# An audio tower block: router probabilities laid out expert by expert for the rank count

## Chip, cores and metric

The kernel runs on one core of a Trainium2 chip. The metric is the device time of one execution in microseconds (us). The times of the kernel before are three runs, and one further execution was recorded by the profiler.

## What is computed

For each of 8 samples the reference keeps the best 525 of 750 tokens (192 features), adds a linear attention of 12 heads, and then adds a feed-forward block with a router: each of 4 experts takes the 262 tokens with its highest probabilities.

```python
h = _L0_tok_ref(x, L0_tok_w, L0_tok_b)                       # top 525 of 750 tokens
h = h + _L0_attn_ref(_layernorm(h), Wq, Wk, Wv, Wo, proj)    # random-feature attention
h = h + _L0_ffn_ref(_layernorm(h), w_router, ...)
# in _L0_ffn_ref:
logits = jnp.einsum('bnc,ec->bne', x, w_router)
probs = jax.nn.softmax(logits, axis=-1)
gate, idx = jax.lax.top_k(jnp.swapaxes(probs, 1, 2), cap)    # per expert, over the tokens
dispatch = jax.nn.one_hot(idx, N, dtype=x.dtype)
...
xg = jnp.einsum('becn,bnd->becd', dispatch, y)               # chosen tokens, masked by expert width
...
attn = jax.nn.softmax(jnp.einsum('bhqd,bhkd->bhqk', q, k) * scale, axis=-1)
z = jnp.einsum('becn,beco->bno', combine, o)
```

## The kernel before

A first part (up to some 150 us) scores all tokens, ranks them and scatters them in rank order to DRAM (`sorted_x`). It holds a rank count of its own, over 750 tokens: line 305, 48 instructions, whose first input `row` is contiguous.

Then come ten rounds, each a block of code for all engines that ends in a barrier (L1346). A round works on three samples at once: pass c loads and normalizes sample c, pass a does the linear attention and the router of sample a, pass b the feed-forward block and its softmax attention of sample b. Eight rounds hold pass b; they begin at about 284, 504, 724, 943, 1161, 1380, 1596 and 1810 us of the profile. The first seven of them hold pass a as well, the last does not. Five of the eight (those from 504 to 1380) are one hardware loop.

Within a round every engine's program is woven from the passes by due times written out by hand (`AT`, `RANKS_AT`, `EARLY`, `PRE`); the order is fixed when the kernel is built. The 525 tokens of a sample lie as 105 partitions x 5 (`TP`, `TT`), token = 5p + t.

The router's path: at the end of pass a VectorE (DVE) computes the probabilities of a partition's 5 tokens for 4 experts (L1240, tile `pr`). SyncE stores them to DRAM (`prob_row`, L571), waits, and loads all 2100 of them into every partition (L574), into the space of `fk_nd`, named `prow` there. The round's code on SyncE ends with a wait for that load. In the next round pass b begins with 20 rank instructions on DVE (L1267), one for each t and expert e: it counts over the 525 tokens how many have a higher probability for expert e than the partition's token t; ties go by a bf16 tile `tie`. From the ranks come `chosen` and `gate` (L1272 to L1279) and the masked rows `ym` (L1282, L1285), which TensorE (PE) transposes and projects to Q, K and V of pass b.

Woven between the ranks stand four instructions of pass a on DVE (L1160: what a projected q or k, halves 0 and 1, leaves over its bf16 part). By the due times the first of them stands behind 15 ranks, the second behind 19, then the third and the fourth, then the last rank. ScalarE (ACT) and DVE alternate on them: L943 and L944 read the projection from PSUM, L1160 subtracts, L947 rounds the rest, and GpSimd (POOL) forms a third part (L1048). The parts of q and k go to DRAM and come back as stacked rows (`away` L529 and `back` L538, on SyncE's queue, in a fixed order), first those of pass a (`work`, to `pq` and `pk`), behind them those of pass b (`gT_w` and `pT`, to `sa` and `sk`). PE starts pass b's scores (L798) when `sa` and `sk` are complete; their maxima are taken on DVE (L1302).

Of the kernel before, what the change touches and what calls it, by code (L numbers as in the profile page):

```python
# [5 lines left out]
F32 = mybir.dt.float32  # L6
# [23 lines left out]
E = 4  # L30
# [120 lines left out]
def tower(nc, x, tok_w, tok_b, wq, wk, wv, wo, projT, wr, gamma, beta, w1T, b1, w2T, b2, out):  # L151
    ctx = ExitStack()
    with ctx:
        def sb(name, shape, dt=F32):
            return ctx.enter_context(nc.sbuf_tensor(name, shape, dt))
# [4 lines left out]
        ps = ctx.enter_context(nc.psum_tensor("ps", [128, 8, 512], F32))  # L160
        sorted_x = nc.dram_tensor("sorted_x", [B * N, C], F32).ap()
        score_row = nc.dram_tensor("score_row", [B, 1, N], F32).ap()
        prob_row = nc.dram_tensor("prob_row", [1, K * E], F32).ap()
        part_d = [nc.dram_tensor(f"part_d{i}", [NPART, C, KP], BF16).ap() for i in range(4)]


# [235 lines left out]
        sh_row = sb("sh_row", [2 * NPART * H, KP], BF16)  # L402

        fk_nd = sb("fk_nd", [128, TT * H * M])
        prow = fk_nd[0:TP, 0:K * E].rearrange("p (k e) -> p k e", e=E)
        fk = fk_nd[0:TP, :].rearrange("p (t f) -> p t f", t=TT)
        nd = fk_nd[:, 0:NG * KP].rearrange("p (g c) -> p g c", g=NG)
        cT = sb("cT", [128, NG, 2 * M])
# [3 lines left out]
        ym = sb("ym", [TP, TT, C + 1])  # L412
        lg = sb("lg", [TP, TT, E])
        lg_s = sb("lg_s", [TP, 4, TT])
        pr = sb("pr", [TP, 3, TT, E])
        unread = sb("unread", [TP, UNREAD, W2C])
        rank2 = sb("rank2", [TP, TT, E])
        chosen = sb("chosen", [TP, E, TT])
# [90 lines left out]
        def one_round(c, a, b, d=None, last=False):  # L509
# [4 lines left out]
            with nc.Block() as block:  # L514
# [5 lines left out]
                def _(sp):  # L520
# [21 lines left out]
                    def pass_a():  # L542
                        yield 0

                        if with_b:
                            sp.wait_ge(q["kept"], 1)
                        sp.dma_start(tok[:, :, :], kept_tokens(a)).then_inc(q["h_in"], 16)
                        yield AT["k0"]
                        away(0, 0, "sq", 2)
                        away(0, 1, "mid", 2)  # L550
                        back(0, 0)
                        away(0, 2, "lo", 2)
                        yield AT["v"]
                        away(1, 0, "sq", 4)
                        back(0, 1)
                        away(1, 1, "mid", 4)
                        back(0, 2)
                        back(1, 0)
                        away(1, 2, "lo", 4)
                        back(1, 1)  # L560
                        back(1, 2)
                        yield AT["shift"]
                        taken(sp, "shift")
                        for i, dst in enumerate((pq, pk)):
                            for k in range(NPART):
                                r = (i * NPART + k) * H
                                sp.dma_start(dst[SK + k:SK + k + 1, :, :],
                                             sh_row[r:r + H, :]).then_inc(q["shift_in"], 16)
                        yield AT["prob"]
                        sp.wait_ge(q["prob"], 1)  # L570
                        sp.dma_start(prob_row.rearrange("a (p t) -> (a p) t", t=TT * E),  # L571
                                     pr[:, 2, :, :].rearrange("p t e -> p (t e)")).then_inc(q["prob_out"], 16)
                        sp.wait_ge(q["prob_out"], 16)
                        sp.dma_start(fk_nd[0:TP, 0:K * E], prob_row.to_broadcast([TP, K * E])).then_inc(  # L574
                            q["prob_in"], 16)
                        yield ATT + len(LATE_B)
                        sp.wait_ge(q["prob_in"], 16)
# [522 lines left out]
                def _(dve):  # L1100
                    n = 0

                    def go(ins):
                        nonlocal n
                        n += 1
                        ins.then_inc(q["chain"], 1)
# [11 lines left out]
                    def place():  # L1118

                        if len(unread_by) >= UNREAD:  # L1120
                            dve.wait_ge(q["chain"], unread_by[-UNREAD])
                        unread_by.append(n + 1)
                        return unread[:, len(unread_by) % UNREAD, :]
# [29 lines left out]
                    def pass_a():  # L1153
# [78 lines left out]
                        if with_b:  # L1232
# [4 lines left out]
                        dve.wait_ge(q["exps"], 1)  # L1237
                        link(dve.tensor_reduce(lg_s[:, 1, :], pr[:, 0, :, :], AX.X, ALU.add))
                        link(dve.reciprocal(lg_s[:, 2, :], lg_s[:, 1, :]))
                        dve.tensor_tensor(pr[:, 2, :, :], pr[:, 0, :, :],  # L1240
                                          lg_s[:, 2, :].unsqueeze(2).to_broadcast([TP, TT, E]),
                                          ALU.mult).then_inc(q["prob"], 1)

# [15 lines left out]
                    def pass_b():  # L1259
# [4 lines left out]
                        for t in range(TT):  # L1264
                            for e in range(E):
                                yield RANKS_AT + SPREAD["ranks"] * (t + e / E)
                                go(dve.scalar_tensor_tensor(out=place().bitcast(BF16)[:, 0:K], in0=prow[:, :, e],  # L1267
                                                            scalar=pr[:, 2, t, e:e + 1], in1=tie[:, t, :],
                                                            op0=ALU.subtract, op1=ALU.is_gt,
                                                            accum_out=rank2[:, t, e:e + 1]))  # L1270
                        settle()
                        link(dve.tensor_scalar(chosen[:, :, :], rank2[:, :, :].rearrange("p t e -> p e t"),  # L1272
                                               float(CAP), None, ALU.is_lt))
                        link(dve.tensor_tensor(gate[:, :, :], chosen[:, :, :],
                                               pr[:, 2, :, :].rearrange("p t e -> p e t"), ALU.mult))

                        for e in range(E - 2, -1, -1):
                            go(dve.tensor_tensor(chosen[:, e, :], chosen[:, e, :], chosen[:, e + 1, :], ALU.add))
# [101 lines left out]
```

## Time and profile before

| | |
|---|---|
| median of 3 runs | 1977.71 us (1975.48 to 1982.4) |
| profiled execution: its own time | 1994.69 us |
| profiled execution: span from first to last instruction | 1992.9 us |
| mean granted TensorE clock | 0.768 of full |
| PE busy | 1408.3 us (71% of the span) |
| DVE busy | 1051.1 us (53%) |
| ACT busy | 607.4 us (30%) |
| POOL busy | 423.9 us (21%) |

No engine is busy all the time, so busy shares alone do not say what a change is worth: the waits of a round do. A row of the timeline gives an instruction's start, its duration, engine, line and tiles, and in brackets how long the engine stood idle before it and what released it. On DVE the next instruction starts before the recorded end of the one ahead, so what a row costs the instructions behind it is the distance from start to start.

### The profile page before, as it was taken

To read this page: it belongs to the slowest core of one execution; us is meant where nothing else is said; L and a number is where in the kernel's file an instruction comes from. 1 tells how busy PE (TensorE), PEld (TensorE's weight loads), DVE (VectorE), ACT (ScalarE), POOL (GpSimd) and SP (SyncE) were. 2 spreads that over 40 slices of the span, in tenths; PEclk is the share of its full clock that TensorE was granted. 3 is DMA by queue.
4 is the path that set the end of the run, shared out by engine and by line. 5 is a ranking of instruction groups with operands and counts; after the bars stand their busy time and mean duration, and the time that the engine had idled before them with its cause. 6 is when DMAs were issued, how large, how long until landed. Compare 5 with 4: busy or idle time off the path is not lost. (4 is left out here: it accounts for less than half of the span.)

```text
span 1992.9 us, 25786 instructions
## 1 busy us (share of the span) xinstructions
PE 1408.3 (71%) x9552; PEld 960.0 (48%) x9552; DVE 1051.1 (53%) x3125; ACT 607.4 (30%) x1513; POOL 423.9 (21%) x281
## 2 busy tenths in 40 slices
PE   0006537698778976897769867897779876883697
PEld 0004325456555564555545555555555655553445
DVE  3642074455636662656545562666455564566271
ACT  0002203154214613253315522351315431450243
POOL 3751322121203112302203120401221120310000
PEclk9997557589676977599766977598758966696789
DMA  2624017100450018001620036001800053000500
GB/s 114 156 69 90 2 35 136 29 2 28 88 92 3 10 40 158 2 2 43 107 60 2 27 63 118 2 10 36 154 11 1 27 104 76 3 19 9 82 1 10
DMA packets 48709, 100.62 MB, mean 50 GB/s; under 512 B 12578, under 2 KB 34895, under 8 KB 47736
## 3 DMA queue, kind: packets, MB, share of 16 engines
q1 hardware_dynamic: 42668, 89.46, 22.6%
q0 software_dynamic: 4608, 4.66, 0.9%
q10 hardware_dynamic: 1300, 4.70, 0.6%
q8 instruction: 86, 1.41, 0.3%
q14 instruction: 47, 0.39, 0.1%
HBM read 70.50 MB, written 27.32 MB: 49 GB/s over the span
## 5 line engine op out<-in xcount | busy, mean ns | idle before, releaser
L1302 DVE TENSOR_REDUCE mxh<-ps 105x1 f32<-105x263 f32 x960 | 357.4, 423 | 319.7 <-PE ps L798 313.2
L798 PE MATMUL ps<-sk,sa 112*105 112x263 bf16 x960 | 295.8, 391 | 114.0 <-DMA sk<-part_d 89.6
L1013 ACT ACTIVATE pT<-ps 105x263 f32<-105x263 f32 x960 | 306.5, 397 | 191.9 <-PE ps L823 189.3
L798 PEld LDWEIGHTS ps<-sk,sa 112*105 112x105 bf16 x960 | 136.0, 161 | 256.7 <-issue 129.9
L823 PE MATMUL ps<-sa,sk 115*105 115x263 bf16 x960 | 228.8, 313 | 12.6 <-ACT pT L1013 6.8
L650 PE MATMUL ps<-yT_nd,w_s 96*128 96x263 f32 (+3 forms) x640 | 202.9, 482 | 11.5 <-ACT gT_w L914 6.7
L1267 DVE SCALAR_TENSOR_TENSOR unread<-fk_nd,pr,tie 105x525 bf16<-105x525 f32 x160 | 180.5, 1196 | 20.4 <-issue 17.6
L640 PE MATMUL ps<-ident,xn 105*96 105x105 f32 x160 | 27.0, 329 | 213.9 <-PEq L1346 180.4
L650 PEld LDWEIGHTS ps<-yT_nd,w_s 96*128 96x128 f32 (+3 forms) x640 | 141.4, 228 | 54.6 <-issue 19.4
L823 PEld LDWEIGHTS ps<-sa,sk 115*105 115x105 bf16 x960 | 122.8, 136 | 89.8 <-ACT pT L1013 79.3
L837 PE MATMUL ps<-pT,va 105*32 105x263 f32 x1920 | 139.6, 410 | 5.1 <-ACT pT L1013 5.1
L1167 DVE TENSOR_REDUCE top<-ps 105x12 f32<-105x768 f32 x80 | 76.4, 955 | 121.3 <-PE ps L675 119.7
L640 PEld LDWEIGHTS ps<-ident,xn 105*96 105x96 f32 x160 | 20.8, 166 | 221.1 <-issue 210.8
L675 PE MATMUL ps<-proj_k,pk 112*105 112x64 bf16 (+1 forms) x960 | 98.2, 275 | 33.4 <-DMA pk<-sh_row 29.8
L1040 POOL TENSOR_TENSOR rstd<-var_e,neg_half 105x5 f32<-105x5 f32 x24 | 28.9, 1203 | 437.2 <-DVE var_e L1134 437.1
L675 PEld LDWEIGHTS ps<-proj_k,pk 112*105 112x105 bf16 (+1 forms) x960 | 99.3, 209 | 44.2 <-DMA pk<-sh_row 32.1
L1057 POOL TENSOR_SCALAR fk_nd<-fk_nd 105x768 f32<-105x768 f32 x40 | 85.5, 2137 | 120.1 <-ACT fk_nd L914 119.2
L894 PE MATMUL ps<-w2h_s,gT_w 128*105 128x192 f32 x480 | 96.1, 356 | 8.4 <-ACT sa L914 8.4
L1048 POOL TENSOR_TENSOR work<-work 96x526 bf16<-96x526 f32 x32 | 62.2, 1943 | 159.7 <-ACT work L947 159.7
L894 PEld LDWEIGHTS ps<-w2h_s,gT_w 128*105 128x105 f32 x480 | 87.4, 190 | 11.3 <-ACT sa L914 9.9
L914 ACT ACTIVATE gT_w<-ps 128x526 f32<-128x526 f32 x48 | 27.5, 609 | 212.0 <-PE ps L650 211.9
L914 ACT ACTIVATE fk_nd<-ps 105x768 f32<-105x768 f32 (+1 forms) x64 | 47.0, 735 | 134.3 <-PE ps L675 107.7
(158 smaller groups left out, 1821.0 us busy)
## 6 DMA issues: line engine op xcount, KB each, us to landing
pq<-part_d SPq DMA_DIRECT2D x56, 197.2 KB, 6.2
pk<-part_d SPq DMA_DIRECT2D x56, 197.2 KB, 7.9
sa<-part_d SPq DMA_DIRECT2D x56, 197.2 KB, 6.1
sk<-part_d SPq DMA_DIRECT2D x56, 197.2 KB, 6.4
part_d<-work SPq DMA_DIRECT2D x48, 197.2 KB, 6.1
fk_nd<-prob_row SPq DMA_DIRECT2D x8, 861.3 KB, 5.2
part_d<-gT_w SPq DMA_DIRECT2D x24, 197.2 KB, 5.4
part_d<-pT SPq DMA_DIRECT2D x24, 197.2 KB, 7.3
```

Of the source, the lines that this page charges most:

```text
L650: ins = pe.matmul(ps[0:m, k + i, 0:W2C], w[0:kk, g, c0:c0 + m], src[0:kk, g, W2C * i:W2C * (i + 1)], start=(g == 0), stop=(g == 1))
L675: ins = pe.matmul(ps[0:TP, k + h // 8, M * (h % 8):M * (h % 8 + 1)], src[0:depth, h, cols(t)], proj_k[0:depth, :], start=True, stop=True)
L798: pe.matmul(ps[0:TP, a_bank["s1", item], 0:n], sa[0:SK, h, cols(t)], sk[0:SK, h, W2C * half:W2C * half + n], start=True, stop=True).then_i ...
L823: pe.matmul(ps[0:TP, a_bank["s2", 2 * i + half], 0:W2C], sk[:, h, cols(t)], sa[:, h, W2C * half:W2C * (half + 1)], start=True, stop=True). ...
L837: ins = pe.matmul(ps[32 * j:32 * (j + 1), PV_BANK + half, 0:W2C], va[:, t, GH * g + j, :], pT[:, n % 2, j, W2C * half:W2C * (half + 1)], s ...
L894: pe.matmul(ps[0:TP, k, 0:C], gT[:, f, cols(t)], w2h_s[:, f, :], start=(f == 0), stop=False)
L914: takes(act.activation(dst, src, func, scale=scale), name)
L1013: act.activation(pT[:, n % 2, i % GH, W2C * half:W2C * (half + 1)], ps[0:TP, a_bank["s2", 2 * i + half], 0:W2C], ACT.Exp, scale=DH ** -0.5 ...
L1057: pool.tensor_scalar(fk[:, t, :], fk[:, t, :], 1e-4, None, ALU.add).then_inc(q["eps_k"], 1)
L1167: takes(dve.tensor_reduce(top[:, i, t, :], wide(f"{pre}{t}").rearrange("p (h m) -> p h m", m=M), AX.X, ALU.max), f"{pre}{t}")
L1267: go(dve.scalar_tensor_tensor(out=place().bitcast(BF16)[:, 0:K], in0=prow[:, :, e], scalar=pr[:, 2, t, e:e + 1], in1=tie[:, t, :], op0=ALU ...
L1302: dve.tensor_reduce(mxh[:, h, t, half:half + 1], ps[0:TP, a_bank["s1", item], 0:W2C - half], AX.X, ALU.max).then_inc(q["s1_free"], 1)
```

## The change

The probabilities are kept expert by expert: in `prow` the 525 values of one expert lie side by side (before, 4 words apart), and the partition's own values move from `pr[:, 2]` to a tile `prob` of shape 105 x 4 x 5. DVE writes `prob` through a rearranged view, the store to DRAM writes four pieces of 5 words from each partition (before, one piece of 20 words), and the load into all partitions is unchanged. Each engine has as many instructions as before, in the same order.

```diff
-        prob_row = nc.dram_tensor("prob_row", [1, K * E], F32).ap()
+        prob_row = nc.dram_tensor("prob_row", [1, E * K], F32).ap()
...
-        prow = fk_nd[0:TP, 0:K * E].rearrange("p (k e) -> p k e", e=E)
+        prow = fk_nd[0:TP, 0:K * E].rearrange("p (e k) -> p e k", e=E)
...
-        pr = sb("pr", [TP, 3, TT, E])
+        pr = sb("pr", [TP, 2, TT, E])
+        prob = sb("prob", [TP, E, TT])
...
-                        sp.dma_start(prob_row.rearrange("a (p t) -> (a p) t", t=TT * E),
-                                     pr[:, 2, :, :].rearrange("p t e -> p (t e)")).then_inc(q["prob_out"], 16)
+                        sp.dma_start(prob_row.rearrange("a (e p t) -> (a p) e t", e=E, t=TT),
+                                     prob[:, :, :]).then_inc(q["prob_out"], 16)
...
-                        dve.tensor_tensor(pr[:, 2, :, :], pr[:, 0, :, :],
+                        dve.tensor_tensor(prob[:, :, :].rearrange("p e t -> p t e"), pr[:, 0, :, :],
                                           lg_s[:, 2, :].unsqueeze(2).to_broadcast([TP, TT, E]),
                                           ALU.mult).then_inc(q["prob"], 1)
...
-                                go(dve.scalar_tensor_tensor(out=place().bitcast(BF16)[:, 0:K], in0=prow[:, :, e],
-                                                            scalar=pr[:, 2, t, e:e + 1], in1=tie[:, t, :],
+                                go(dve.scalar_tensor_tensor(out=place().bitcast(BF16)[:, 0:K], in0=prow[:, e, :],
+                                                            scalar=prob[:, e, t:t + 1], in1=tie[:, t, :],
                                                             op0=ALU.subtract, op1=ALU.is_gt,
                                                             accum_out=rank2[:, t, e:e + 1]))
...
-                        link(dve.tensor_tensor(gate[:, :, :], chosen[:, :, :],
-                                               pr[:, 2, :, :].rearrange("p t e -> p e t"), ALU.mult))
+                        link(dve.tensor_tensor(gate[:, :, :], chosen[:, :, :], prob[:, :, :], ALU.mult))
```

## Rows read from the trace of the kernel before

**Rows 1.** The page's costliest groups: count | busy us, mean ns of one

```profile
L1302 DVE TENSOR_REDUCE mxh<-ps 105x1 f32<-105x263 f32 x960 | 357.4, 423 | 319.7 <-PE ps L798 313.2
...
L1267 DVE SCALAR_TENSOR_TENSOR unread<-fk_nd,pr,tie 105x525 bf16<-105x525 f32 x160 | 180.5, 1196 | 20.4 <-issue 17.6
...
L1167 DVE TENSOR_REDUCE top<-ps 105x12 f32<-105x768 f32 x80 | 76.4, 955 | 121.3 <-PE ps L675 119.7
```

**Rows 2.** Timeline, DVE, round from 504 us

```profile
506.53 1.14 DVE L1267 SCALAR_TENSOR_TENSOR unread<-fk_nd,pr,tie 105x525 bf16<-105x525 f32 x1
...
521.49 0.70 DVE L1160 TENSOR_TENSOR work<-ps,work 96x526 f32<-96x526 f32 x1
522.11 1.15 DVE L1267 SCALAR_TENSOR_TENSOR unread<-fk_nd,pr,tie 105x525 bf16<-105x525 f32 x1
...
526.39 0.69 DVE L1160 TENSOR_TENSOR work<-ps,work 96x526 f32<-96x526 f32 x1
528.78 0.70 DVE L1160 TENSOR_TENSOR work<-ps,work 96x526 f32<-96x526 f32 x1 [1.70 <-ACT pT L944]
...
536.35 0.17 DVE L1285 COPY ym<-chosen 105x5 f32<-105x5 f32 x1
```

**Rows 3.** Timeline, the other engines in the same stretch

```profile
503.51 2.22 POOL L1078 TENSOR_TENSOR base_b<-tok,u 105x960 f32<-105x960 f32 x1 [16.42 <-POOLq L1346]
...
522.25 5.79 PE L660 MATMUL ps<-wv_s,xT 96*105 96x192 f32 x20 [5.20 <-DVE work L1160]
...
523.26 0.59 ACT L944 ACTIVATE pT<-ps 96x526 f32<-96x526 f32 x1
```

**Rows 4.** Timeline, ACT, SyncE's queue and PE, up to pass b's scores

```profile
541.61 6.77 SPq L538 DMA_DIRECT2D pk<-part_d  x4
...
547.52 0.60 ACT L999 ACTIVATE gT_w<-ps 96x526 bf16<-96x526 f32 x1 [1.35 <-PE ps L650]
...
548.42 1.44 SPq L529 DMA_DIRECT2D part_d<-gT_w  x2
...
577.90 0.65 PE L798 MATMUL ps<-sk,sa 112*105 112x263 bf16 x2 [11.02 <-DMA sk<-part_d]
```

**Rows 5.** Timeline, DVE, the rank count over 750 tokens in the first part

```profile
61.15 0.99 DVE L305 SCALAR_TENSOR_TENSOR above<-row,score_b,tie_s 125x750 bf16<-125x750 f32 x1
...
62.07 0.99 DVE L305 SCALAR_TENSOR_TENSOR above<-row,score_b,tie_s 125x750 bf16<-125x750 f32 x1
```

**Rows 6.** Timeline, DVE, round from 724 us

```profile
726.91 1.15 DVE L1267 SCALAR_TENSOR_TENSOR unread<-fk_nd,pr,tie 105x525 bf16<-105x525 f32 x1 [4.44 <-issue]
...
742.97 0.73 DVE L1160 TENSOR_TENSOR work<-ps,work 96x526 f32<-96x526 f32 x1
```

**Rows 7.** Timeline, DVE and PE, the last round with pass b

```profile
1810.10 3.02 DVE L1267 SCALAR_TENSOR_TENSOR unread<-fk_nd,pr,tie 105x525 bf16<-105x525 f32 x1 [1.34 <-PEq L1346]
...
1833.26 0.18 DVE L1272 TENSOR_SCALAR chosen<-rank 105x20 f32<-105x20 f32 x1
...
1836.02 1.99 PE L640 MATMUL ps<-ident,ym 105*96 105x105 f32 x10 [28.50 <-DVE ym L1285]
```

**Rows 8.** Timeline, the store and load of the probabilities and the end of their round

```profile
276.13 0.32 SPq L571 DMA_DIRECT2D prob_row<-pr  x1
...
277.49 0.32 SPq L574 DMA_DIRECT2D fk_nd<-prob_row  x1
...
284.16 0.06 DVE L1262 MEMSET yT_nd<- 97x2 f32 x1 [3.08 <-PEq L1346]
...
479.11 0.32 SPq L574 DMA_DIRECT2D fk_nd<-prob_row  x1
```

**Rows 9.** The page's DMA issues: count, KB each, median us to landing

```profile
fk_nd<-prob_row SPq DMA_DIRECT2D x8, 861.3 KB, 5.2
```

**Rows 10.** Windows of 10 us: length, busy of PE, PEld, DVE, ACT, POOL, granted clock, DMA

```profile
620.00:630.00 10.00, 9.61 (x43) 4.83 (x42) 6.00 (x17) 6.10 (x15) 7.98 (x6) 0.50 0.00 0
...
650.00:660.00 10.00, 9.40 (x183) 6.11 (x183) 5.32 (x14) 5.89 (x16) 0.00 (x0) 1.00 0.01 3
```

## Prediction

> **What bounds the kernel now.** I began with the costliest groups of the page. The rank instruction L1267 stands there with 160 instructions, 180.5 us and 1196 ns each [rows 1], and hardly any idle time ahead of it: DVE is the engine that others wait for while it runs. Whether that matters is read in the timeline of a round. In the round from 504 us DVE goes from one rank to the next without a gap (the second starts at 506.53); the first L1160 of pass a starts at 521.49, behind 15 ranks, although ACT's halves of it were there long before, and PE stands idle 5.20 us until it is done [rows 2, 3]. Four more ranks follow, then the second L1160 at 526.39. Only the third and fourth wait for ACT (1.70 us each). The last rank follows, and `ym` is finished at 536.5 [rows 2].
>
> From there two chains lead to pass b's scores. One carries pass a's parts through DRAM: SyncE issues the last loads of `pk` until 541.61 + 6.77 = 548.38. The other is `ym`, the projections and ACT's L999, done at 547.52 + 0.60 = 548.12. Behind both stands SyncE's store of `gT_w` at 548.42. From then on transfers rule, and PE starts the scores at 577.90 after 11.02 us of idling for `sk` [rows 4]. So the two chains are within 0.3 us of each other, the first the later one, and both hang on the ranks. What the ranks lose, the start of the scores gains, as long as nothing that does not move up is met on the way. Nothing of that kind is in these rows: POOL's L1078 is over at 505.7 [rows 3], and the L943/L944 pair of the first q half is needed only at the first L1160.
>
> In the last round with pass b there is no pass a: 20 ranks run in a row from 1810.10 to 1833.26, and PE idles 28.50 us for `ym` [rows 7]. There the ranks are on the path without any doubt.
>
> **The rank instruction now.** From 506.53 to 521.49 there are 14 ranks: 1.069 us from start to start [rows 2]. In the round from 724 us 15 ranks take 16.06 us: 1.071 us [rows 6]. I take 1.07.
>
> **The rank instruction after.** No row has this shape with the new layout, so I bound it. The same operation with the same types and a contiguous first input is L305 in the first part: 750 columns, 62.07 - 61.15 = 0.92 us from start to start [rows 5]. That is an upper end, since it has 225 columns more. What a column costs is seen in one kind of reduction at two widths: (955 - 423) / (768 - 263) = 1.05 ns [rows 1]. So 0.92 - 225 x 0.00105 = 0.684 us. A lower end is L1160, 526 columns with two inputs and no accumulated sum, at 522.11 - 521.49 = 0.62 us [rows 2]. L305 is the nearest row, differing in width alone, so I take 0.684 and a saving of 1.07 - 0.684 = 0.386 us for a rank, 0.15 at the one end and 0.45 at the other. The present 1.07 for 525 columns against 0.92 for 750 says that a present column costs far more than one of L305, and the distance of 16 bytes between its words is the difference in form between the two. The other differences (105 partitions for 125, and where `tie` starts) are in the rivals.
>
> The Trainium skill (Vector Engine (DVE) Microarchitecture Reference, section 5.2, measured stream behaviour) gives this a rule and prices: a port keeps its full rate only while words come in adjacent pairs, 1.054 ns for a column then, and 1.73 to 1.75 where a source hops at each element. As an estimate by that page the saving is 525 x (1.74 - 1.054) = 0.36 us a rank, a sum near 53 us instead of the one below; the trace's 0.386 from rows 2, 5 and 1 is used.
>
> **How many ranks count.** In a round with pass a, the second L1160 stands behind 19 ranks, and everything on the pass a chain follows it in a fixed beat of 2.4 us. The second L1160 must also wait for ACT: L944 ends at 523.26 + 0.59 = 523.85, 2.36 us after the first L1160 started [rows 2, 3]. After the change 0.62 + 4 x 0.684 = 3.36 us lie between the two, so ACT stays hidden, by 1.0 us. If DVE's ranks were shorter still, ACT would be next. The 20th rank adds its 0.386 to the `ym` chain alone, which is the earlier one.
>
> The first rank of a round is special. In four rounds it takes about 3 us (3.02 in the last one), because it starts together with POOL's L1078 of 2.2 us; in the round from 504 us it is over at 506.53, 0.8 us after POOL's 505.73 [rows 2, 3, 7]. I count no saving for it. In the four rounds of the loop after its first one DVE starts 4.4 us late, for instructions ("issue"; 17.6 us in all, four times 4.4), and meets no POOL [rows 1, 6]; there all 19 count.
>
> The sum: 4 loop rounds x 19, 3 rounds with pass a x 18, and in the last round 19 of its 20 ranks: 76 + 54 + 19 = 149 ranks x 0.386 = 57.5 us.
>
> **What the change adds.** L1240 writes 20 words with a hop between them: even at twice a present rank's excess of (1.07 - 0.684) / 525 = 0.7 ns a word this is under 0.03 us. `gate` now reads in order, again 20 words. The store of the probabilities has 420 pieces of 20 bytes for 105 of 80. No row has such a store. Now the time from its issue to the issue of the load behind it is 1.36 us [rows 8]. Below: the bytes are the same, so nothing. Above: four times the whole, 5.4, so 4.1 us more, as if nothing in it were fixed. I take 0.6, since most of a small transfer's time is fixed. In most rounds this is hidden: the load is issued at 479.11, lands 5.2 later at 484.3, and the next round begins at 503.5, 19 us of cover [rows 3, 8, 9]. What covers it is the tail of pass b. In the round before the first pass b there is no such tail: the load is issued at 277.49 and lands at 282.7, DVE idles 3.08 us and the barrier lets go at 284.1 [rows 8, 9]. There each tenth counts, once. So -0.6 us for the kernel.
>
> Nothing else moves: the queue's order, the number of instructions and the bytes of all other transfers stay.
>
> **Sum.** 57.5 - 0.6 = 56.9 us. The profiled execution took 1994.7 us, 17 us above the median of the runs (0.9%); it would become 1937.8. Ranks are DVE time at a fixed rate, so I take the same microseconds off the median: 1977.7 - 56.9 = 1920.8, forecast 1921 us.
>
> **Rivals.**
>
> *Half of the experts pay something.* In the new layout expert e starts at e x 2100 bytes, for e = 1 and 3 not at a multiple of 8, and `tie` for odd t not at a multiple of 4. L305's inputs do not show that case. For it: no row shows such a start at full rate. Against it: the present ranks have the same starts of `tie` and all take 1.13 to 1.17. If ten ranks of a round kept a third of the present excess (0.13 us), 8 x 9.5 x 0.13 = 10 us would be missing: 1931. The same section of the Trainium skill has a price for pairs that start on an odd word, 1.30 ns a column; by it the estimate is 525 x 0.25 = 0.13 us too. Chance 0.07.
>
> *Something else on the way to the scores.* A transfer of pass a meets others, or the later start is set by what did not move. Then a round gives 2 to 6 us rather than 7.2: 1930 to 1962. Against it: the chains were followed above; for it: their distance of 0.3 us, and 30 us of transfers behind them. Chance 0.09.
>
> *The clock helps.* PE's idle 5.20 us before L660 [rows 3] all but goes; if the projections after it are then granted full speed more often, the last round's `ym` chain gains another 1 to 2 us, and other stages likewise: 1900 to 1908. Chance 0.05.
>
> *The layout is not what costs.* If a contiguous rank still took 1.07, the time would be 1977 to 1978. Against it speaks L305 at 0.92 for more columns. Chance 0.03.
>
> *Slower, by the clock.* In each round PE works at half speed for some 65 us after the wait for `sk` (9.61 us of 10 busy at 0.50) and then at full speed (9.40 of 10 busy at 1.00) [rows 10]. PE is nearly always busy in both, so there the clock is time. If the changed idle pattern kept it low for longer, every 10 us at 0.50 instead of 1.00 would cost about 5; from 15 us a round on it eats the gain of 7.2, and at 20 us the time is 1977.7 + 8 x 2.8 = 2000. Against it: the wait for `sk` just ahead of that stretch stays as it is, and the stretch moves with it. Chance 0.04.
>
> **How the numbers follow.** The forecast case has 0.72; its own range is 1912 to 1930, from savings of 0.33 to 0.45 us a rank and the store between 0 and 4.1 us. The range 1908 to 1940 adds the alignment case and part of the second rival. A difference of 0.3% (6 us) is about what a measurement tells from no change. Faster by more: 0.72 + 0.07 + 0.09 + 0.05 = 0.93. Within it: 0.03. Slower: 0.04.
>
> **What would show it.** In the changed profile L1267 should have a mean of about 0.8 us and 0.68 from start to start, the same for all e. In a loop round the first L1160 should stand 10.3 us behind the first rank in place of 16.06; the second 3.4 us after the first; SyncE's store of `gT_w` 7 us earlier in the round; the idle time before L798 about 11 us still; PE's idle time for `ym` in the last round 21 in place of 28.5. Store to load should take 1.4 to 2.5 us for 1.36, and the first round with pass b begin that much later. If experts 1 and 3 differ from 0 and 2, the first rival is at work; if the L1160s come earlier but L798 does not, the second; if L798 comes 7 us earlier and the round's length does not shrink, the clock.

## The result, and the profile after

| | before | after |
|---|---|---|
| median | 1978.71 us (4 runs, 1975.48 to 1982.4) | 1924.34 us (4 runs, 1923.42 to 1926.84) |
| ratio, 95% interval | | 0.9727 [0.9707, 0.9747] |
| span of the profiled execution | 1992.9 us | 1921.7 us |

The change saves 54 us where 57 were forecast. The interval of the ratio makes that 50 to 58 us. The line numbers of the changed kernel are one higher from L416 up to L1275.

The page's costliest groups after, the columns as in [rows 1]:

```profile
L1302 DVE TENSOR_REDUCE mxh<-ps 105x1 f32<-105x263 f32 x960 | 357.3, 423 | 311.8 <-PE ps L799 305.4
...
L1268 DVE SCALAR_TENSOR_TENSOR unread<-fk_nd,prob,tie 105x525 bf16<-105x525 f32 x160 | 119.3, 809 | 21.4 <-issue 17.2
```

The rank's mean fell from 1196 to 809 ns, its sum from 180.5 to 119.3 us. The maxima, an operation that nothing changed, stand at 423 ns as before: the change of speed is the ranks', not the engine's.

Timeline after, DVE, in the round that begins at 492 us and (the last three rows) in the next one, to be held against [rows 2, 6]:

```profile
491.83 2.73 DVE L1268 SCALAR_TENSOR_TENSOR unread<-fk_nd,prob,tie 105x525 bf16<-105x525 f32 x1 [1.41 <-PEq L1346]
...
494.50 0.76 DVE L1268 SCALAR_TENSOR_TENSOR unread<-fk_nd,prob,tie 105x525 bf16<-105x525 f32 x1
...
504.11 0.69 DVE L1161 TENSOR_TENSOR work<-ps,work 96x526 f32<-96x526 f32 x1
...
507.47 0.69 DVE L1161 TENSOR_TENSOR work<-ps,work 96x526 f32<-96x526 f32 x1
...
509.86 0.70 DVE L1161 TENSOR_TENSOR work<-ps,work 96x526 f32<-96x526 f32 x1 [1.70 <-ACT pT L945]
...
517.07 0.16 DVE L1285 COPY ym<-chosen 105x5 f32<-105x5 f32 x1
...
705.03 0.77 DVE L1268 SCALAR_TENSOR_TENSOR unread<-fk_nd,prob,tie 105x525 bf16<-105x525 f32 x1 [4.28 <-issue]
...
705.72 0.76 DVE L1268 SCALAR_TENSOR_TENSOR unread<-fk_nd,prob,tie 105x525 bf16<-105x525 f32 x1
...
715.33 0.70 DVE L1161 TENSOR_TENSOR work<-ps,work 96x526 f32<-96x526 f32 x1
```

In the loop round 15 ranks take 715.33 - 705.03 = 10.30 us, 0.687 us each. Between the first and second L1161 lie 3.36 us, and from the second on the beat of 2.4 us with its 1.70 us of waiting for ACT is what it was.

Timeline after, the other engines, for [rows 3, 4]:

```profile
508.21 0.90 PE L661 MATMUL ps<-wv_s,xT 96*105 96x192 f32 x4 [0.17 <-DVE work L1161]
...
521.31 5.33 SPq L539 DMA_DIRECT2D pk<-part_d  x4
...
527.05 0.60 ACT L1000 ACTIVATE gT_w<-ps 96x526 bf16<-96x526 f32 x1 [0.17 <-PE ps L651]
...
527.68 1.72 SPq L530 DMA_DIRECT2D part_d<-gT_w  x2
...
555.28 0.65 PE L799 MATMUL ps<-sk,sa 112*105 112x263 bf16 x2 [10.52 <-DMA sk<-part_d]
```

PE's 5.20 us of idling for the first L1160 are down to 0.17 at the last four matmuls of that group. The two chains still meet at SyncE's store of `gT_w`, which starts 35.8 us into the round (44.9 before); here the chain of `ym` is the later one, by a us. Which of the two is later differs from round to round, before the change too: in the first profile it is pass a's in four of the seven rounds, `ym`'s in three. The wait for `sk` ahead of the scores is there as before, 10.52 for 11.02 us.

Timeline after, the store and load of the probabilities with the end of their round, and the last round's wait for `ym`, for [rows 7, 8]:

```profile
274.69 0.34 SPq L572 DMA_DIRECT2D prob_row<-prob  x1
...
277.07 0.33 SPq L575 DMA_DIRECT2D fk_nd<-prob_row  x1
...
283.56 0.06 DVE L1263 MEMSET yT_nd<- 97x2 f32 x1 [3.94 <-PEq L1346]
...
1766.61 1.63 PE L641 MATMUL ps<-ident,ym 105*96 105x105 f32 x8 [21.13 <-DVE ym L1285]
```

Store to load takes 2.38 us for 1.36, and DVE's idle time ahead of that one barrier grew from 3.08 to 3.94 us. In the last round PE waits 21.13 us in place of 28.50: 7.4 us less.

### The profile page after: what moved, and what is told of

It is laid out like the page before. It is cut to its first block and busy times, and to the rows that moved or that the text cites. A ratio compares the mean times of both kernels' runs of the same rounds, so it can differ in the third digit from the quotient of the medians.

```text
span 1921.7 us, 25786 instructions
## 1 busy us (share of the span) xinstructions
PE 1386.2 (72%) x9552; PEld 944.8 (49%) x9552; DVE 990.5 (52%) x3125; ACT 607.6 (32%) x1513; POOL 413.7 (22%) x281
## 5 line engine op out<-in xcount | busy, mean ns | idle before, releaser
L651 PEld LDWEIGHTS ps<-yT_nd,w_s 96*128 96x128 f32 (+3 forms) x640 | 140.0, 226 | 50.0 <-issue 18.5
L1268 DVE SCALAR_TENSOR_TENSOR unread<-fk_nd,prob,tie 105x525 bf16<-105x525 f32 x160 | 119.3, 809 | 21.4 <-issue 17.2
L915 ACT ACTIVATE xT<-ps 96x840 f32<-96x840 f32 (+1 forms) x32 | 18.5, 602 | 206.3 <-PE ps L641 206.3
```

What stands on the lines that cost most here:

```text
L651: ins = pe.matmul(ps[0:m, k + i, 0:W2C], w[0:kk, g, c0:c0 + m], src[0:kk, g, W2C * i:W2C * (i + 1)], start=(g == 0), stop=(g == 1))
L915: takes(act.activation(dst, src, func, scale=scale), name)
```

## The experiments

Each run left a profile, and I read the same marks of a round in all of them: the start of the fourth L1160, the copy that ends `ym`, the store of `gT_w` and the first score matmul. Positions are given in us from the round's first instruction on DVE.

**c0_before** and **c1_after**: both kernels once more, without an edit.

> The kernel before once more, for a second profile of it. Its first profile ran 17 us over the median of its runs, and against it the changed kernel's profile gained 71 us where the timed runs gained 54. Expected: ratio 1.000 within its interval, L1267 at 1.07 us from start to start, the second L1160 at 21.0 or 22.8 us into a round as before. If the distance from the fourth L1160 to the first L798 of a round (44 to 47 us in the first profile) is shorter here in most rounds, the 17 us were chance in the transfers; if it is the same, the changed kernel gains something between L1160 and L798 that my sum does not have.

> The changed kernel once more, beside the woven one. Runs of the kernel before spread over 20 us by now. My sum: 57 us less than before, ratio 0.971 to 0.973; a second profile should have the fourth L1161 at 20.4 and 18.4 us into a round as the first one, and the distance from it to the first L799 near 44 us, the same as before the change within the scatter between rounds. Rival (the change also shortens the transfers): that distance is 1.5 us or more below the kernel before in both profiles.

c0_before took 1986.2 us over 10 runs (1977.5 to 2004.3) beside 1985.4 for the same kernel's 23 runs: ratio 1.002 [0.9987, 1.0053]. c1_after took 1928.5 over 6 runs (1905.0 to 1939.7): 0.973 [0.9693, 0.9766], as at first. Its profile is one of an execution of 1905.0 us, c0_before's of one of 2004.3. Means over the seven rounds with pass a, worked out from the timelines:

| | before | c0_before | after | c1_after |
|---|---|---|---|---|
| fourth L1160 | 26.6 | 26.6 | 19.3 | 19.3 |
| first score matmul | 71.7 | 73.2 | 62.7 | 62.9 |
| between the two | 45.2 | 46.6 | 43.5 | 43.6 |
| from the first score matmul to the next round | 146.3 | 146.8 | 146.5 | 145.2 |

The first row repeats to a tenth of a us, and the change moves it by 7.3 us. The copy that ends `ym`, which has the 20th rank ahead of it as well, moves by 7.6 us (31.7 to 24.1), and the store of `gT_w`, where the two chains meet, by 8.0 us in the first pair and 7.7 in the second.

The third row scatters from round to round by 10 us (40.2 to 50.1); transfers stand in that stretch. Between the two profiles of the kernel before, 10 us apart, it has the whole difference. Between the two of the changed kernel, 18 us apart, it has none: 8 us of it lie ahead of the first of the eight rounds and 9 us behind the scores, and what makes them is open. The gain of 71 us between the two first profiles is 58 us at the marks of the first row (7 x 7.3, and 7.4 in the last round) and 12 us in the third row, which differs by as much between two profiles of one kernel.

Whether the stretch of the third row also gained is not settled. The expectation's sign of a gain is there to the letter (1.7 and 1.6 us below the first profile of the kernel before, 3.1 and 3.0 below the second). But with two more kernels' profiles (e1_hop_read 44.5, e2_old_store 44.9) the three with slow ranks have 45.4 on average and the three with fast ranks 44.0, a difference of 1.4 us with a standard error of about 0.8, and 0.35 of it is the 20th rank, which stands in this stretch.

**e1_hop_read**: the change without its core, the contiguous read. The first input again takes every 4th word, a step that the text calls a hop.

```diff
+        prow4 = fk_nd[0:TP, 0:K * E].rearrange("p (k e) -> p k e", e=E)
...
-                                                            in0=prow[:, e, :],
+                                                            in0=prow4[:, :, e],
```

> The changed kernel with everything of the change but the rank's first input, which steps 4 words again; it reads words of other experts for it, so the ranks and the output are not the reference's. My theory (the hop of the first input is the whole cost): 1.07 us from start to start for a rank, and 1979 us or up to 1 us more by the store. Rival (the contiguous pointer scalar, the smaller tile or the store brings part of it): well under 1975 us.

1989.0 us (10 runs) beside 1985.4: ratio 1.0016 [0.9984, 1.0049]. Its timeline, DVE, a loop round:

```profile
720.29 1.14 DVE L1269 SCALAR_TENSOR_TENSOR unread<-fk_nd,prob,tie 105x525 bf16<-105x525 f32 x1 [4.29 <-issue]
...
736.34 0.70 DVE L1162 TENSOR_TENSOR work<-ps,work 96x526 f32<-96x526 f32 x1
```

16.05 us for 15 ranks, 1.07 each. With the new tile, scalar pointer and store in place and only the first input hopping, the whole gain is gone. The hop is the cause; by the interval the rest of the change brings at most some 3 us.

**e2_old_store**: the changed kernel with one piece of 80 bytes for each partition.

```diff
-                        sp.dma_start(prob_row.rearrange("a (e p t) -> (a p) e t", e=E, t=TT),
-                                     prob[:, :, :]).then_inc(q["prob_out"], 16)
+                        sp.dma_start(prob_row.rearrange("a (p t) -> (a p) t", t=TT * E),
+                                     prob[:, :, :].rearrange("p e t -> p (e t)")).then_inc(q["prob_out"], 16)
```

> The changed kernel with the old store of one piece of 80 bytes for each partition, which puts the probabilities in the wrong order, so that the ranks and the output are not the reference's. My theory: the store's pieces cost their excess once, before the first round with pass b; issue of the store to issue of the load goes back from 2.4 to about 1.4 us, and the time falls by 0.5 to 1 us, to 1923.5. Rival (the small pieces disturb other transfers in each round): 3 us or more less than the changed kernel.

1926.5 us (6 runs, 1920.8 to 1940.3), ratio 0.9724 [0.9674, 0.9775], beside 0.973 of c1_after. The effect of 1 us is far below what these runs tell; nor do they rule out the rival's 3 us. The timeline does show the step, store to load 276.29 to 277.65:

```profile
276.29 0.32 SPq L572 DMA_DIRECT2D prob_row<-prob  x1
...
277.65 0.32 SPq L575 DMA_DIRECT2D fk_nd<-prob_row  x1
```

Here the 420 pieces of 20 bytes cost 2.38 - 1.36 = 1.02 us over 105 of 80 bytes. That pair is at the upper end. Each profile has eight such stores: 1.78 to 2.43 us in after and c1_after (2.06 on average, 2.01 in the first round of c1_after), 1.34 to 1.38 in before and c0_before but for two (1.51, 1.66; 1.39 on average). So the small pieces cost 0.7 us on average, in single stores 0.4 to 1.1.

**e3_forms_in, e8_forms_line, e10_pairs_of_8**: the rank's first input in other forms, one for each t. Of e3_forms_in:

```diff
-                                go(dve.scalar_tensor_tensor(out=place().bitcast(BF16)[:, 0:K], in0=prow[:, e, :],
+                                by4 = flat.rearrange("p (k f) -> p k f", f=4)
...
+                                if t == 1:
+                                    in0_v = flat[:, 0:2 * K].rearrange("p (k f) -> p k f", f=2)[:, :, e % 2]
+                                if t == 2:
+                                    in0_v = by4[:, :, e]
+                                if t >= 3:
+                                    o = t - 3
+                                    in0_v = by4[:, 0:262, o:o + 2]
...
+                                go(dve.scalar_tensor_tensor(out=out_v, in0=in0_v,
```

Of e8_forms_line and of e10_pairs_of_8:

```diff
+                                if t == 0:
+                                    in0_v = flat[:, 0:524 * 3].rearrange("p (k f) -> p k f", f=3)[:, :, e % 3]
+                                if t == 1:
+                                    in0_v = flat[:, e:e + 524]
...
+                                if t < 4:
...
+                                    in0_v = fk_nd[0:TP, t:t + 262 * 8].rearrange("p (k f) -> p k f", f=8)[:, :, 0:2]
```

> Five forms of the rank's first input in one kernel, one for each t (the ranks are then not the reference's): t=0 contiguous, t=1 every 2nd word, t=2 every 4th word, t=3 two adjacent words of each 4 starting on an even word, t=4 the same starting on an odd word (262 x 2 columns). Theory A (a rank is slow where its words do not come in adjacent pairs on 8 bytes): 0.687 for t=0, about 1.07 for t=1 and t=2, 0.687 for t=3, 0.80 or so for t=4. Theory B (lines of 16 bytes, two hits in each needed): t=1 fast (0.69), t=2 slow, t=3 and t=4 both fast or both alike. Theory C (any step but 1 is slow): all but t=0 at 1.07.

> More forms of the rank's first input, one for each t, 524 columns (not the reference's ranks): t=0 every 3rd word, t=1 contiguous from word e = 0 to 3, t=2 two adjacent words of each 4 that start at the 4th (they lie in two lines of 16 bytes), t=3 the same starting at the 3rd word (in one line), t=4 two adjacent words of each 8. Before it every 2nd word went at full rate, every 4th did not. Theory of lines (two words used in each 16 bytes are enough): t=1, t=3, t=4 at 0.69 us, t=2 about as slow as every 4th word, 1.07, t=0 between, since every third line or so gives two words. Theory of distance (a step of 8 bytes or less is free, more is not): t=2 like t=3, both with one long hop for two columns.

> Two adjacent words of each 8 as the rank's first input, starting at word 0, 1, 2 and 3 for t = 0 to 3 (524 columns), and for t=4 every 8th word, 262 columns (not the reference's ranks). So far all forms fit one price: 1.78 ns for each new line of 16 bytes, and never less than 1.04 ns a column (every 2nd word 0.5 lines a column, 3rd 0.75, 4th 1). The pairs of each 4 words that start at the 4th fit too, because the second word of a pair shares its line with the first of the next. Theory of lines: three of the four starts 0.68 us, and one, the one whose pair lies across two lines, 1.07 us. Theory of runs (any two adjacent words are enough): all four 0.68 us. For t=4 both expect 0.60 us, as every 4th word had at 262 columns; if the length of the hop counted, it would be more.

Of these three and of e4_forms_out there is one execution each (1948.4, 1932.3, 1917.4 and 1908.4 us), which serves for the time of single ranks only.

Timeline of e3_forms_in, DVE, the changes of form in a loop round (t=0, t=1, t=2 first and second, t=3 first and second):

```profile
707.45 0.77 DVE L1281 SCALAR_TENSOR_TENSOR unread<-fk_nd,prob,tie 105x525 bf16<-105x525 f32 x1 [4.40 <-issue]
...
710.21 0.77 DVE L1281 SCALAR_TENSOR_TENSOR unread<-fk_nd,prob,tie 105x525 bf16<-105x525 f32 x1
...
712.95 1.14 DVE L1281 SCALAR_TENSOR_TENSOR unread<-fk_nd,prob,tie 105x525 bf16<-105x525 f32 x1
714.02 1.15 DVE L1281 SCALAR_TENSOR_TENSOR unread<-fk_nd,prob,tie 105x525 bf16<-105x525 f32 x1
...
717.23 0.79 DVE L1281 SCALAR_TENSOR_TENSOR unread<-fk_nd,prob,tie 105x524 bf16<-105x524 f32 x1
717.92 0.79 DVE L1281 SCALAR_TENSOR_TENSOR unread<-fk_nd,prob,tie 105x524 bf16<-105x524 f32 x1
```

Every 2nd word (710.21 to 712.95, four ranks) runs at the contiguous rate, every 4th at 1.07. Timeline of e8_forms_line, DVE, every 3rd word (first two rows) and contiguous:

```profile
707.97 0.90 DVE L1282 SCALAR_TENSOR_TENSOR unread<-fk_nd,prob,tie 105x524 bf16<-105x524 f32 x1 [4.28 <-issue]
...
708.80 0.91 DVE L1282 SCALAR_TENSOR_TENSOR unread<-fk_nd,prob,tie 105x524 bf16<-105x524 f32 x1
...
711.32 0.75 DVE L1282 SCALAR_TENSOR_TENSOR unread<-fk_nd,prob,tie 105x524 bf16<-105x524 f32 x1
```

Timeline of e10_pairs_of_8, DVE, the last of t=2 and the first two of t=3, then two of t=4 (every 8th word, 262 columns):

```profile
714.33 0.76 DVE L1277 SCALAR_TENSOR_TENSOR unread<-fk_nd,prob,tie 105x524 bf16<-105x524 f32 x1
...
715.01 1.16 DVE L1277 SCALAR_TENSOR_TENSOR unread<-fk_nd,prob,tie 105x524 bf16<-105x524 f32 x1
...
716.08 1.16 DVE L1277 SCALAR_TENSOR_TENSOR unread<-fk_nd,prob,tie 105x524 bf16<-105x524 f32 x1
...
721.36 0.68 DVE L1277 SCALAR_TENSOR_TENSOR unread<-fk_nd,prob,tie 105x262 bf16<-105x262 f32 x1
...
721.96 0.68 DVE L1277 SCALAR_TENSOR_TENSOR unread<-fk_nd,prob,tie 105x262 bf16<-105x262 f32 x1
```

All forms together, start to start, with the new lines of 16 bytes (four words) that a column opens on average:

| first input (4-byte words) | columns | us | lines a column |
|---|---|---|---|
| contiguous, from any of 4 words | 524, 525 | 0.685, 0.686 | 0.25 |
| every 2nd | 525 | 0.685 | 0.5 |
| every 3rd | 524 | 0.84 | 0.75 |
| every 4th | 525 | 1.07 | 1 |
| pairs of each 4, from word 0, 1, 2 or 3 | 524 | 0.685 | 0.5 |
| pairs of each 8, from word 0, 1 or 2 | 524 | 0.685 | 0.5 |
| pairs of each 8, from word 3 | 524 | 1.07 | 1 |

All forms fit one price: a column costs 1.04 ns, or 1.78 ns for each line that it opens, whichever is more, and an instruction 0.14 us besides (0.686 less 525 x 0.00104). For every 3rd word that is 0.14 + 524 x 0.75 x 0.00178 = 0.84, as measured. The last two rows tell lines from runs: the same pairs, shifted by one word until each lies across two lines, cost the full price. Theories A and C of the first run fell with it (every 2nd word is fast, and pairs on an odd word are).

In the second run one forecast of the theory of lines missed: it had the pairs of each 4 words that start at the 4th (t=2) at 1.07 us, and they took 0.685, as the rival "distance" said. The miss was in my count of lines: the second word of such a pair shares its line with the first word of the next pair, so that a column opens 0.5 lines and not 1. That account came after the result, and e10_pairs_of_8 was its test. There the pairs stand too far apart to share a line, and of the four starts just the one across two lines is slow; "distance", for which all four are alike, falls with it. The length of a hop does not count: at 262 columns every 8th word takes 721.96 - 721.36 = 0.60 us, like every 4th in the next run.

The section of the Trainium skill that the prediction drew on (Vector Engine (DVE) Microarchitecture Reference, section 5.2) gave a price near the right one for the old layout. Its rule of pairs on 8 bytes does not agree with these runs, in which every 2nd word, never an adjacent pair, takes 0.685 us. The Trainium skill (SBUF — State Buffer, Specifications (TRN2)) has a row on 16-byte lines with at least two uses in each for full rate; with that the traces agree, 0.685 for two uses and 1.07 for one.

**e4_forms_out**: hops on the other ports, over 262 tokens.

```diff
+                                if t == 1:
+                                    out_v = unread[:, len(unread_by) % UNREAD, :].bitcast(BF16)[:, 0:524].rearrange(
+                                        "p (k f) -> p k f", f=2)[:, :, 0]
+                                if t == 2:
+                                    tie_v = tie[:, t, 0:524].rearrange("p (k f) -> p k f", f=2)[:, :, 0]
+                                if t >= 3:
+                                    in0_v = flat.rearrange("p (k f) -> p k f", f=4)[:, 0:262, e]
```

> Ranks over 262 tokens, again one form for each t (not the reference's ranks): t=0 all contiguous, t=1 the bf16 output at every 2nd place, t=2 the bf16 tie at every 2nd place, t=3 the first input at every 4th word, t=4 both inputs with hops. Theory A (a hop costs on the port that makes it, whatever the other ports do): 0.41 us for t=0, 0.60 for t=3, and t=4 little more than t=3. For bf16 at a step of 4 bytes the words are adjacent, so if the rule counts words, t=1 and t=2 stay at 0.41; if it counts elements, both go to 0.60.

Timeline, DVE, the last of t=2 (tie at every 2nd place) and the first two of t=3:

```profile
706.14 0.48 DVE L1280 SCALAR_TENSOR_TENSOR unread<-fk_nd,prob,tie 105x262 bf16<-105x262 f32 x1
706.55 0.66 DVE L1280 SCALAR_TENSOR_TENSOR unread<-fk_nd,prob,tie 105x262 bf16<-105x262 f32 x1
707.15 0.67 DVE L1280 SCALAR_TENSOR_TENSOR unread<-fk_nd,prob,tie 105x262 bf16<-105x262 f32 x1
```

0.41 us for t = 0, 1 and 2 alike: a bf16 output or tie at a step of 4 bytes costs nothing, which lines explain too (four uses in each). With the hop of 16 bytes a rank takes 0.60 us, and no more where `tie` has its step too (t = 4). From 262 to 525 columns the hopping rank grows by (1.07 - 0.605) / 263 = 1.77 ns a column, the contiguous one by (0.686 - 0.413) / 263 = 1.04.

**e5_half**: faster ranks still. What is next?

```diff
-                                go(dve.scalar_tensor_tensor(out=place().bitcast(BF16)[:, 0:K], in0=prow[:, e, :],
-                                                            scalar=prob[:, e, t:t + 1], in1=tie[:, t, :],
+                                go(dve.scalar_tensor_tensor(out=place().bitcast(BF16)[:, 0:262], in0=prow[:, e, 0:262],
+                                                            scalar=prob[:, e, t:t + 1], in1=tie[:, t, 0:262],
```

> The changed kernel with ranks counted over 262 of the 525 tokens, so the choice of tokens is not the reference's. A rank should take 0.687 - 263 x 0.00104 = 0.41 us from start to start. If DVE's time stayed the bound, 19 ranks would give 5.2 us more a round, 8 x 5.2 = 42 us, 1883 us. My theory says that ACT and the first q projection are next: the first L1160 can not start before 7.8 us into the round, the second 2.4 us behind it, so the fourth comes at some 15 us in place of 18.4 in a loop round and the gain is 3 us a round on that chain, about 24 us in all: 1900 us, with idle time of DVE ahead of the first or second L1160.

1896.1 us (4 runs, 1891.1 to 1905.9), ratio 0.9557 [0.9498, 0.9616], 28 to 32 us less than the changed kernel. That is nearer the second theory (24) than the first (42), but the interval leaves room for both; the marks decide. Its timeline, DVE, the first L1161 of a loop round that began at 702.21:

```profile
710.65 0.70 DVE L1161 TENSOR_TENSOR work<-ps,work 96x526 f32<-96x526 f32 x1 [2.17 <-ACT pT L945]
```

DVE now waits 2.17 us for ACT and the first projection. The fourth L1161 comes at 15.4 to 16.9 us into a round for 18.4 to 20.4, 3.1 us earlier on average, as the second theory had it. In the last round, where no pass a stands between, `ym` gains 5.5 us, the whole saving of 20 ranks by 0.27.

**e6_woven, e9_woven_again** and **e7_woven_hop**: the same ranks in another order. The four L1160 are moved ahead between the ranks, in the changed kernel (e6_woven, and once more as e9_woven_again beside c1_after) and in the kernel before (e7_woven_hop, with 1.6, 2.1, 2.6, 3.1).

```diff
-LEFT_AT = 2.75
+LEFT_DUE = {"q0": 2.8, "q1": 3.3, "k0": 3.8, "k1": 4.3}
...
-                                yield AT[name] + LEFT_AT
+                                yield LEFT_DUE[name]
```

> The changed kernel with the four L1160 (here L1161) of pass a moved ahead between the ranks: behind 12, 14, 16 and 18 ranks in place of 15, 19, 19 and 19. If the ranks' place ahead of these four is what holds the round, the fourth comes at 15.5 us into a loop round in place of 18.4 and ym at about 20 in place of 23.3: 3 us a round, 8 rounds less the last, 21 us, 1903 us. Rival (the transfers behind them set the start of the scores by themselves): under 8 us gained.

> The woven kernel once more, on the same chip as the changed kernel. In the first try its profile had the fourth L1161 2 to 3 us earlier, ym 1 to 2 us earlier and the store of gT_w 1.4 us earlier on average over the changed kernel's. So I expect 1.4 to 2.5 us a round with pass a, 10 to 17 us less than the changed kernel. Rival (the transfers' scatter eats it): less than 6 us.

> The kernel before (ranks with the hop) with the four L1160 behind 7, 9, 11 and 13 ranks. Pass a's chain then gains some 9 us a round, but ym gains only what DVE no longer idles, 3.4 us. My reading, that both chains meet at SyncE's store of gT_w and the later one counts: 3.5 us x 7 = 24 us gained, 1954 us. Rival (pass a's chain alone holds the round): 7 x 7 or more, 1930 us or below.

e6_woven took 1909.6 us (6 runs), ratio 0.9612 [0.9569, 0.9655]; e9_woven_again 1910.3 us (6 runs), 0.9624 [0.9582, 0.9665], where c1_after beside it had 0.973 [0.9693, 0.9766]. By the medians the order gives 15 us more in the first session and 18 in the second, by the ratios 21 to 23 with an uncertainty of some 10. That is in line with the 21 expected at first and at or above the 10 to 17 expected for the second try; the rivals (under 8, under 6) did not hold, and this version beats both kernels. The fourth L1161 stands at 15.5 to 17.4 us (18.4 to 20.4 without it), `ym` at 21.0 to 22.9 (23.3 to 25.2).

e7_woven_hop took 1966.4 us (4 runs) beside 1984.9: ratio 0.99 [0.9858, 0.9942], 18.5 us gained, 12 to 28 by the interval. That has room for the 24 forecast and rules out the rival, but the forecast's reason did not hold. The fourth L1160 came 6 to 9 us earlier, and SyncE's loads of `pk` were issued 7 to 9 us ahead of the store of `gT_w` in every round. `ym` came only 0.7 us earlier on average (between 0.2 later and 1.1 earlier), and the store of `gT_w` 1.1 to 1.3 us. So the two chains do meet at that store and the later one counts there, as I had read it; but by it I would have had to forecast less than 10 us. The distance from that store to the scores was 26.9 us on average for 28.4, 29.7 and 27.9 in the three profiles with slow ranks (before, c0_before, e1_hop_read). That pass a's transfers, out of the way sooner, leave pass b's more room would fit; with a scatter of 24 to 33 us in single rounds it is not shown.

Why `ym` gained so little is in its timeline, DVE and POOL:

```profile
723.56 1.17 DVE L1267 SCALAR_TENSOR_TENSOR unread<-fk_nd,pr,tie 105x525 bf16<-105x525 f32 x1
...
725.27 2.02 DVE L1267 SCALAR_TENSOR_TENSOR unread<-fk_nd,pr,tie 105x525 bf16<-105x525 f32 x1
...
727.23 1.95 DVE L1267 SCALAR_TENSOR_TENSOR unread<-fk_nd,pr,tie 105x525 bf16<-105x525 f32 x1
```

```profile
723.31 4.98 POOL L1048 TENSOR_TENSOR work<-work 96x526 bf16<-96x526 f32 x2 [10.77 <-ACT work L947]
730.55 1.30 POOL L1048 TENSOR_TENSOR work<-work 96x526 bf16<-96x526 f32 x1 [2.27 <-ACT work L947]
```

A rank beside POOL's L1048 can take 1.94 to 2.02 us for 1.15, and POOL's first two took 3.08 and 1.94 us (4.98 together) where one alone takes 1.18. Moved among the ranks, the L1160 bring their POOL work along, and DVE and POOL hold each other up. Four ranks of the round shown cost 0.8 to 0.9 us more in this way, 3.3 us, about as much as I had expected `ym` to gain. It is not so for every rank, though: 25 of the 58 ranks (first ranks of a round left out) that overlap an L1048 in this profile are long, and none of the 35 in the kernel before, where it is POOL that pays. Its rows there, POOL and three ranks:

```profile
522.94 4.52 POOL L1048 TENSOR_TENSOR work<-work 96x526 bf16<-96x526 f32 x1 [17.21 <-ACT work L947]
```

```profile
523.18 1.15 DVE L1267 SCALAR_TENSOR_TENSOR unread<-fk_nd,pr,tie 105x525 bf16<-105x525 f32 x1
524.26 1.13 DVE L1267 SCALAR_TENSOR_TENSOR unread<-fk_nd,pr,tie 105x525 bf16<-105x525 f32 x1
525.33 1.13 DVE L1267 SCALAR_TENSOR_TENSOR unread<-fk_nd,pr,tie 105x525 bf16<-105x525 f32 x1
```

In e6_woven and e9_woven_again, too, no such rank is long (0.77 us at most). What decides which of the two waits is not shown.

## Why the prediction was right

**What bounds the kernel.** Right. The ranks' time stood on the path of every round: the mark behind them moved by 7.3 us a round with pass a, as 18 or 19 ranks by 0.386 say, and 7.4 in the last round, and the store at which the two chains meet moved with them; e1_hop_read takes it all back with the hop alone.

**The price of a rank.** 1.07 us before, as read. After, 0.687 for a forecast of 0.684, from L305 scaled by a column's price. The method, the same operation elsewhere in the kernel less the columns it has too many, needed nothing of the mechanism.

**How many ranks count.** 149 were taken. The first rank of four rounds, counted at nothing beside POOL's L1079, gained 0.3 us as well (3.0 to 2.7 us; 494.50 less 491.83 in the round shown): 1.2 us in all that the sum lacked. The 20th rank was counted at nothing, since `ym`'s chain was read as the earlier one. That holds for the round shown, but in three of the seven rounds of the same profile that chain is the later one by 0.3 us. At 0.386 us a round this is 1 us or so.

**The store.** 0.6 us forecast. In the one place where it counts, 1.0 was measured between the issues in one profile and 0.7 in the other; hidden in the seven other rounds.

**The sum.** 57 us against 54 with 50 to 58 by the interval. With the first ranks and the store corrected it is 57.5 + 1.2 - 1.0 = 57.7. That the difference is more than chance is not shown. One range was added up wrongly: from savings of 0.33 to 0.45 us a rank and a store between 0 and 4.1 us follow 1911 to 1933 us and not 1912 to 1930. Nothing hangs on it, since the measured time lies within both.

**The rivals.** No expert and no t is dearer: ranks take 0.748 to 0.77 us in all but the first places, and e8_forms_line has contiguous rows from each of four words at 0.685. With lines the starts at odd words cost nothing; the prediction had this only as a chance, without a row that showed it. The clock neither helped nor hurt: from the first score matmul to the next round it is 145.2 to 146.8 us on average in all four profiles. Something else on the way to the scores did not show: the store of `gT_w` moved by all that the ranks gave, and the wait for `sk` stayed. The layout was what cost. What the prediction had not seen is how far the executions of one kernel scatter (1962.7 to 2001.7 in 23 runs of the kernel before). That makes a single pair of profiles misleading: the first pair differs by 71 us where the medians differ by 54. The absolute time of 1924 against 1921 owes something to luck as well, for the same kernel before had medians of 1982.0 to 1986.2 in the later runs, against the 1977.7 that the forecast started from.

## What to carry to other kernels

Look for vector instructions whose start-to-start time is well above 1.04 ns a column, and compare with the same operation over a contiguous operand in the same trace: the difference, times the count, times the share that stands on the path, is the gain. Lay out a table that is read once for each of several consumers by consumer, even if the small store that writes it becomes finer; where that is not possible, two 4-byte words used in each 16 bytes are already enough. Then ask what shares the queue with the long instructions: putting the short ones that others wait for between them gave roughly another third of the gain. Look first at what follows them onto other engines, as with the slow ranks the same move made some ranks wait for POOL.

## What the runs showed of the hardware

- DVE's time for the first input of this operation (f32 in SBUF) goes by lines of 16 bytes: 1.78 ns for each line that a column opens, against 1.04 ns a column. Every 2nd 4-byte word is free, every 3rd takes 0.84 us for 524 columns, every 4th 1.07; pairs that straddle a line cost 1.07, the same pairs a word earlier 0.685.
- A two-input DVE instruction and a POOL instruction on SBUF can hold each other up: in e7_woven_hop ranks of 1.15 us took 1.94 to 2.02 us and POOL's of 1.18 us, two in a row, 4.98 us. In the kernel before only POOL paid, 4.52 us beside ranks that kept 1.13 to 1.15.
- The store of 8.2 KB in 420 pieces of 20 bytes took 0.4 to 1.1 us longer from issue to the next issue than in 105 of 80 bytes, 0.7 on average over 16 stores of each kind.
